# Three products of a pair in a row behind one wait for all parts, in an attention and gated-adapter kernel on eight cores

### Which function is being tuned?

```python
xn = layernorm(x)                       # x: (2, 1024, 512)
q = xn @ Wq + bq                        # 32 heads of 128
k = xn @ Wk + bk; v = xn @ Wv + bv      # 8 groups of 128, one for 4 heads of q
q, k = rope(q), rope(k)
probs = softmax(where(causal, q @ k.T / sqrt(128), min))
attn = (probs @ v) @ Wo + bo            # 4096 -> 512
base = xn @ W_base.T + b_base
moe = gated low-rank adapters of xn (8 experts, rank 16)
out = x + attn + base + 2 * moe
```

### What was edited?

The three helpers that each do one kind of matmul for a whole list of factors give way to one that does the three matmuls of a pair of factors in a row. Every unit waits for all its low parts (which are made after the high ones) ahead of its first matmul. `turn_prob` waits once for the whole half of the rows in place of once per row tile. Number and shapes of the matmuls stay, and so do the lists of steps of all engines and what the other engines do.

```diff
-            def high_products(to, factors, first=True):
-                for n, (lhs, rhs) in enumerate(factors):
-                    pe.matmul(to, lhs[HI], rhs[HI], start=first and n == 0, stop=False)
-
-            def rhs_low_products(to, factors):
-                for lhs, rhs in factors:
-                    pe.matmul(to, lhs[HI], rhs[LO], start=False, stop=False)
-
-            def lhs_low_products(to, factors, last=True):
-                for n, (lhs, rhs) in enumerate(factors):
-                    mm = pe.matmul(to, lhs[LO], rhs[HI], start=False,
-                                   stop=last and n == len(factors) - 1)
+            def product(to, lhs, rhs, first=True, last=True):
+                for n, (a, b) in enumerate(((HI, HI), (HI, LO), (LO, HI))):
+                    mm = pe.matmul(to, lhs[a], rhs[b], start=first and n == 0,
+                                   stop=last and n == 2)
                 return mm
...
                 if what == "k":
-                    factors = [(parts(wk_parts, k),
-                                parts(xnT, k, slice(half * CH, (half + 1) * CH)))
-                               for k in range(KT)]
-                    pe.wait_ge(wk_hi, g + 1)
-                    pe.wait_ge(x_hi, QT + TC * (half + 1))
-                    high_products(to, factors)
+                    pe.wait_ge(wk_lo, g + 1)
                     pe.wait_ge(x_lo, QT + TC * (half + 1))
-                    rhs_low_products(to, factors)
-                    pe.wait_ge(wk_lo, g + 1)
-                    mm = lhs_low_products(to, factors)
+                    for k in range(KT):
+                        mm = product(to, parts(wk_parts, k),
+                                     parts(xnT, k, slice(half * CH, (half + 1) * CH)),
+                                     first=k == 0, last=k == KT - 1)
                 else:
-                    load = 2 * g + half
+                    pe.wait_ge(x_lo, QT)
                     for n in range(2):
...
-                        pe.wait_ge(x_hi, QT)
-                        if u == 0 and n == 0:
-                            pe.wait_ge(wq0_hi, 1)
-                        else:
-                            pe.wait_ge(wq_hi, load + 1)
-                        high_products(head, factors)
-                        pe.wait_ge(x_lo, QT)
-                        rhs_low_products(head, factors)
                         if u == 0 and n == 0:
                             pe.wait_ge(wq0_lo, 1)
                         else:
-                            pe.wait_ge(wq_lo, load + 1)
-                        mm = lhs_low_products(head, factors)
+                            pe.wait_ge(wq_lo, 2 * g + half + 1)
+                        for k in range(KT):
+                            at = (n * KT + k) * D
+                            mm = product(to[:, n * SQ:(n + 1) * SQ],
...
             def score(n):
...
-                if t in (0, TC):
-                    pe.wait_ge(rot_hi, units)
+                if t == 0:
+                    pe.wait_ge(rot_lo, g * UNITS + 3)
...
             def turn_prob(c):
                 found, _ = blocks(c)
                 half = CHUNKS[c % NC][0]
+                pe.wait_ge(p_normed, c // NC * ST + (ST if half else TC))
                 to = take_bank("pt", c)
...
                     for t in range(first, TC * half + TC):
-                        pe.wait_ge(p_normed, c // NC * ST + t + 1)
...
             def attend(c):
...
-                pe.wait_ge(p_hi, c + 1)
+                pe.wait_ge(p_lo, c + 1)
```

More of the change, by code:

```diff
@@ L57 @@
 HI, LO = 0, 1
-PRODUCTS = 3
 ACT_NORM, DVE_NORM = 0, 1
@@ L1093, in project @@
                         else:
-                            pe.wait_ge(wq_lo, load + 1)
-                        mm = lhs_low_products(head, factors)
+                            pe.wait_ge(wq_lo, 2 * g + half + 1)
+                        for k in range(KT):
+                            at = (n * KT + k) * D
+                            mm = product(to[:, n * SQ:(n + 1) * SQ],
+                                         parts(wq_part(2 * g + half), slice(at, at + D)),
+                                         parts(xqT, k),
+                                         first=k == 0, last=k == KT - 1)
                 mm.then_inc(proj_done, 1)
@@ L1099, in project_v @@
                 to = take_bank("v", w)
+                pe.wait_ge(wv_lo, w // V_UNITS + 1)
+                if w < V_UNITS:
+                    pe.wait_ge(x_lo, QT + 2 * (w + 1))
                 for n in range(2):
                     t = 2 * (w % V_UNITS) + n
[L1102 to L1113, removed]
+                    for k in range(KT):
+                        mm = product(to[:, n * 2 * D:(n + 1) * 2 * D],
+                                     parts(xnT, k, slice(t * P, (t + 1) * P)),
+                                     parts(wv_parts, k), first=k == 0, last=k == KT - 1)
                 mm.then_inc(v_done, 1)
@@ L1117, in score @@
                 g, t = divmod(n, ST)
-                units = g * UNITS + (3 if t < TC else 4)
-                if t in (0, TC):
-                    pe.wait_ge(rot_hi, units)
+                if t == 0:
+                    pe.wait_ge(rot_lo, g * UNITS + 3)
                 if n == 0:
                     pe.wait_ge(x_lo, XT)
+                if t == TC:
+                    pe.wait_ge(rot_lo, g * UNITS + 4)
                 if n:
@@ L1130, in score @@
                     n_keys = min(n_keys, (t + 1) * P - at)
[L1131 to L1138, removed]
+                    mm = product(row[:, at // n_keys, :] if t == TC else row[:, at:at + n_keys],
+                                 parts(qT[:, g % 2], slice(t * P, (t + 1) * P)),
+                                 parts(kT[:, g % 2], slice(at, at + n_keys)))
                 mm.then_inc(scored, 1)
@@ L1157, in attend @@
                 h = 2 * g + half
-                if k in (0, EARLY) and h:
-                    pe.wait_ge(ctx_lo, h)
-                values = g // 2 * V_UNITS + 2 * (half + 1)
                 if k in (0, EARLY):
-                    pe.wait_ge(v_hi, values)
-                pe.wait_ge(p_hi, c + 1)
+                    pe.wait_ge(v_lo, g // 2 * V_UNITS + 2 * (half + 1))
+                    if h:
+                        pe.wait_ge(ctx_lo, h)
+                pe.wait_ge(p_lo, c + 1)
                 found, _ = blocks(c)
[L1165 to L1182, removed]
+                for j, first, at, n in found:
+                    queries = attended[:, :].rearrange("p (r q) -> p r q", r=RH)
+                    mm = product(queries[:, :, (first - TC * half) * RI:P],
+                                 parts(v[:, g // 2 % 2], j, slice(g % 2 * D, (g % 2 + 1) * D)),
+                                 parts(probT[:, c % PARTS], slice(at, at + n)),
+                                 first=j == 0, last=j == TC * half + TC - 1)
                 mm.then_inc(pv_done, 1)
@@ L1186, in project_out @@
                 g, r = divmod(n, RH)
[L1187 to L1193, removed]
-                pe.wait_ge(wo_lo, n + 1)
[L1195 to L1199, removed]
+                pe.wait_ge(ctx_lo, 2 * g + 2)
+                pe.wait_ge(wo_lo, n + 1)
+                for t in range(QT):
+                    mm = product(summed_out[:, t, :], parts(ctxT[:, t], slice(r * P, (r + 1) * P)),
+                                 parts(wo_parts[:, n % 2], slice(None)), first=n == 0, last=False)
                 mm.then_inc(out_done, 1)
@@ L1203, in project_last @@
                 t, r = divmod(n, RH)
+                pe.wait_ge(ctx_lo, 2 * GROUPS - 1 + t)
                 load, at = LAST_WO + r // 2, r % 2 * HID
[L1205 to L1210, removed]
@@ L1211, in project_last @@
                 pe.wait_ge(wq_lo, load + 1)
-                rhs_low_products(to, factors)
-                pe.wait_ge(ctx_lo, 2 * GROUPS - 1 + t)
-                lhs_low_products(to, factors, last=r == RH - 1).then_inc(last_done, 1)
+                product(summed_out[:, t, :], parts(ctxT[:, t], slice(r * P, (r + 1) * P)),
+                        parts(wq_part(load), slice(at, at + HID)), first=False,
+                        last=r == RH - 1).then_inc(last_done, 1)
             def gate_products(t):
-                to = take_bank("gate", t)[:, 0:NGATE]
@@ L1218, in gate_products @@
-                factors = [(parts(xqT, k, slice(t * P, (t + 1) * P)), parts(wv_parts, k))
-                           for k in range(KT)]
-                pe.wait_ge(wv_hi, GROUPS // 2 + 1)
-                high_products(to, factors)
+                to = take_bank("gate", t)
                 pe.wait_ge(wv_lo, GROUPS // 2 + 1)
-                rhs_low_products(to, factors)
-                lhs_low_products(to, factors).then_inc(gate_done, 1)
+                for k in range(KT):
+                    mm = product(to[:, 0:NGATE], parts(xqT, k, slice(t * P, (t + 1) * P)),
+                                 parts(wv_parts, k), first=k == 0, last=k == KT - 1)
```

(26 more changed lines are left out.)

### Where does the old version spend its time?

How to read it: one execution, slowest core, us unless ns; L and a number is a source line. 1 busy time by engine, 2 the same in 40 slices (tenths; PEclk the granted TensorE clock), 3 DMA queues, 4 the chain that set the end, 5 groups by cost and what they waited for, 6 DMA issues and landing times.

```text
span 353.0 us, 5948 instructions; the slowest of 8 cores (351.5 to 353.0 us)
## 1 busy us (share of the span) xinstructions
PE 336.0 (95%) x2113; PEld 303.3 (86%) x2113; DVE 267.8 (76%) x589; ACT 189.7 (54%) x378; POOL 199.7 (57%) x136
## 2 busy tenths in 40 slices
PE   0699998999999999999999999999999999999996
PEld 0689988898989898898989998998989998898884
DVE  3879689987896878686876878686977878667552
ACT  2586445636644645645544646645544746565550
POOL 0358677545773387817682477817681467833650
PEclk9999999999999999999999999999999999999999
DMA  7946102050440040051340040051230042007501
GB/s 170 325 110 216 63 0 89 2 175 7 148 121 0 2 145 6 0 181 32 116 121 0 3 149 3 0 180 52 98 119 2 2 149 91 29 2 205 95 0 59
DMA packets 12972, 28.84 MB, mean 82 GB/s; under 512 B 1552, under 2 KB 1808, under 8 KB 12944
## 3 DMA queue, kind: packets, MB, share of 16 engines
q1 hardware_dynamic: 12944, 28.47, 26.3%
HBM read 27.94 MB, written 0.52 MB: 81 GB/s over the span
## 4 chain that ended last, share of the span: by engine, by line
PE 90%; DVE 5%; DMA 2%; issue 1%; SPq 1%; POOL 0%; ACT 0%; DVEq 0%
PE ring L1036 13%; PE ring L1040 12%; PE ring L1032 12%; PE ring L1149 9%; PE attended L1040 5%; PE attended L1036 5%; PE summed_out L1032 5%; PE attended L1032 5%; PE summed_out L1040 5%; PE summed_out L1036 5%; PE scores L1032 5%; PE scores L1040 5%; PE scores L1036 5%; DMA crossed<-in_masks 2%; DVE crossed L835 2%; DVE rot L832 1%
## 5 line engine op out<-in xcount | busy, mean ns | idle before, releaser
L623 ACT ACTIVATE probT<-ring 128x512 fp32r<-128x512 f32 (+1 forms) x80 | 42.8, 546 | 68.4 <-PE ring L1149 67.8
L875 DVE TENSOR_TENSOR probT<-ring,probT 128x512 fp32r<-128x512 f32 (+1 forms) x80 | 49.9, 632 | 24.9 <-ACT probT L623 24.7
L570 POOL TENSOR_TENSOR rot<-rot,crossed 128x512 f32<-128x512 f32 x31 | 42.2, 1362 | 34.1 <-DVE crossed L835 34.1
L712 ACT ACTIVATE prob<-prob,row_max 128x128 f32<-128x128 f32 (+3 forms) x64 | 49.2, 769 | 18.5 <-DVE row_max L861 18.4
L541 POOL TENSOR_TENSOR wq_parts<-wq_raw,wq_parts 128x1024 fp32r<-128x1024 f32 x15 | 37.3, 2486 | 31.9 <-ACT wq_parts L623 31.9
L861 DVE CUSTOM_DVE_ANT_0 prob<-scores,mask 128x128 f32<-128x128 f32 (+3 forms) x64 | 47.1, 754 | 5.2 <-PE scores L1040 4.5
L541 POOL TENSOR_TENSOR wo_parts<-wo_raw,wo_parts 128x512 fp32r<-128x512 f32 x28 | 36.5, 1306 | 25.3 <-ACT wo_parts L623 25.3
L869 DVE TENSOR_SCALAR prob<-prob,row_inv 128x128 f32<-128x128 f32 (+3 forms) x64 | 43.6, 681 | 2.3
L1149 PE MATMUL ring<-ident,prob 128*128 128x128 f32 x288 | 42.1, 273 | 0.0
L1149 PEld LDWEIGHTS ring<-ident,prob 128*128 128x128 f32 x288 | 33.9, 140 | 3.6
L1032 PE MATMUL scores<-kT,qT 128*128 128x512 f32 (+3 forms) x96 | 34.8, 362 | 0.5 <-DVE row_max L861 0.5
(11 more groups left out here) (149 smaller groups left out, 789.8 us busy)
## 6 DMA issues: line engine op xcount, KB each, us to landing
wq_raw<-in_wq SPq DMA_DIRECT2D x14, 512.0 KB, 4.5
wo_raw<-in_wo SPq DMA_DIRECT2D x28, 256.0 KB, 3.4
prob<-in_x SPq DMA_DIRECT2D x4, 512.0 KB, 9.0
wk_raw<-in_wk SPq DMA_DIRECT2D x8, 256.0 KB, 3.3
wv_raw<-in_wv SPq DMA_DIRECT2D x4, 512.0 KB, 5.7
cos_sin<-in_tables SPq DMA_DIRECT2D x2, 512.0 KB, 7.2
wq_raw<-in_wbase SPq DMA_DIRECT2D x2, 512.0 KB, 4.2
wq_raw<-in_wo SPq DMA_DIRECT2D x2, 512.0 KB, 4.4
```

Source lines behind the costliest of these rows:

```text
L623: return act.activation(to, source, ACT.Copy)
L712: act.activation(prob_row(t), prob_row(t), ACT.Exp, bias=row_max[:, t:t + 1], scale=-1.0, accum_out=row_sum[:, t:t + 1]).then_inc(exp_done, 1)
L875: dve.tensor_tensor(probT[:, c % PARTS, LO, 0:n], bank("pt", c)[:, 0:n], probT[:, c % PARTS, HI, 0:n].bitcast(f32), ALU.subtract)\
```

### How long did it take before?

| | us |
|---|---|
| time, median of 3 runs | 355.43 (355.12 to 355.47) |
| the profiled execution's own time | 354.9 |
| its span, slowest core | 353.0 |
| PE (TensorE) busy | 336.0 |
| DVE (VectorE) busy | 267.8 |
| POOL (GpSimd) busy | 199.7 |
| ACT (ScalarE) busy | 189.7 |
| PE busy from 0 to 20 us | 8.47 |
| PE busy from 20 to 60 us | 37.68 |
| PE busy from 160 to 195 us | 35.00 |

### What did the forecast say?

The prediction took TensorE to bound the kernel, busy without a gap through the groups. It summed 1.25 us for q and 0.9 us for k to 2.15 us on top of 355.4, forecasting 357.5 us, range 356.0 to 359.0.

### Faster or slower?

Run time went up by 1.1%.

The changed kernel takes 358.88 us (median of 4 executions, 358.11 to 359.60) against 355.27 us of the kernel before on the same chip: ratio 1.0106, 95% interval 1.0092 to 1.0119 (the two medians alone divide to 1.0102). Executions in which a whole die showed a lower mean clock (372 to 395 us here) are left out of all times and ratios. The profiled execution took 359.6 us; its slowest core, core 7, spans 357.8 us, where the slowest of before spanned 353.0.

A forecast was written before the change was run, and what follows sets the result against it.

The forecast's parts named there:

- The order costs and brings nothing: In all units: doing the three kinds of product in a row should neither cost nor bring time, size nothing.
- The first q projection starts 1.25 us later, and this is passed on: At the start: q waits for GpSimd's low part of its weights, beginning about 15.25 us, not 13.98; the chain passes this on.
- 0.9 us of the first k projection move behind its wait: At the start: k's four high products, 0.23 us each, now also wait for VectorE's low parts of x, adding 0.9 us.
- The end adds 0.1 us at most: At the end of the kernel: waiting for low parts adds 0.1 us at most, outside the 2.15 us sum.
- The rival that it named: VectorE and TensorE idle time, 24 to 58 us, absorbs most delay; fewer waits help: about 355.0 us; chance within 0.2%: 0.12.

### Why was the prediction nearly right in the mechanism and too low in the sum?

Two terms of the prediction failed: the loss at the end, put at 0.1 us at most, was 0.7 us; and a loss of TensorE's clock in a lengthened idle time, put at nothing, came on six of 32 cores (four executions of eight).

**The main cause.** The change made the kernel 1.06% slower by the ratio, 358.88 us for 355.27, because units at the two ends of the kernel, where nothing behind takes a wait up, now wait for low parts before their first product instead of doing up to a third of their work in the meantime. With the first q and k projections alone put back the time was 356.32 us (ratio 1.0036); with the products with v of the last group and the last four projections out put back as well it was 356.09 us (1.0010). The 0.1% left is probably in the units behind the first k projection, before 55 us. In the groups between, from 52 to 277 us, the same units start 1.87 to 1.94 us later throughout on core 0: no loss there.

**"The order costs and brings nothing": right.** With the kinds grouped as before but all the waits of the changed kernel, the time was 358.46 us (1.0097), and the distances between units were those of the changed kernel within 0.09 us.

**"The first q projection starts 1.25 us later, and this is passed on": right, 0.1 us too low.** TensorE's idle time ahead of it went from 1.30 to 2.65 us, 1.35 more, since the low part is made of the high one by GpSimd in 1.28 us. With that unit alone put back the time was 357.10 us (1.0046), 2.1 us less by the ratios. The forecast read this from the record of the GpSimd instruction and from the chain of waits, which ran from the end of the q projection over VectorE's steps to the low parts that the first k projection needs; on core 0 it is 7.70 us from the end of the q projection to the first k product that reads low parts before, and 7.76 after.

**"0.9 us of the first k projection move behind its wait": right.** From the end of the q projection to the first v projection TensorE took 9.60 to 9.67 us before and 10.57 to 10.64 on the cores with full clock after: 0.97 us. With the first k projection alone put back the time was 357.59 us (1.0075), and the first scores stood 0.2 us further behind the first v projection, so undoing it brings less than it cost.

**"The end adds 0.1 us at most": wrong, it added 0.7.** This term of the sum was mis-sized, and the forecast gave no row for it. In the kernel before, the last chunk of probabilities had its low part done at 343.54 us and its product begun at 343.49, which alone would be about 0.1 us. The forecast passed over a projection out at 333 us whose high products began 0.16 us before the low part of its weights was done (with latencies, 0.3 us), over the product with v at 339 us, begun 0.1 us behind the low part in question, and over the wait of the last chunk behind those delays. By the starts on core 0 the three cost 0.3 to 0.4, 0.1 and 0.2 us, and nothing behind takes them up. With the first q and k projections as before, putting those units back too moved the start of the last projections from 344.95 to 344.11 us, against 344.13 before.

**The missing step: the clock.** The forecast counted the idle time ahead of the first k projection only as a delay. In the profiled execution three of eight cores lost TensorE's full clock at the end of that idle time of 1.57 us. On core 7 the granted clock was 0.58 and 0.56 in the windows from 28 to 32 us, and 0.50, the lower level, from 29 to 31; its twelve matmuls took 4.37 us, and those of core 0 2.85 us. The metric is the slowest of eight cores, so one such core is enough: three of four executions of the changed kernel had one (mean clock 0.995), at 359.60, 359.09 and 358.68 us; the one without took 358.11 us. With four thrown-away products in the idle time, no core fell in 32, and the time was 358.13 us (1.0089). But with only the order of the products put back, and the idle time as it is, one core in 32 fell, and the time was 358.46 us (1.0097). So a fall follows the idle time only now and then. That the idle time causes it is likely, from the cores whose matmuls had come to full pace equally late: three of three fell behind 1.57 us, none of seven behind 0.4 to 0.5. The Trainium skill, in "TensorE: Matmul & The Clock Gate", section "What's actually happening", says that the clock is passed at half or at full rate by how busy the array has been; the granted clock of these windows, 0.50 and 1.00, agrees. A longer idle time at the start should have made this a rival with its own price.

**The sum as it came out.** 1.35 for q, 0.97 for k and 0.7 for the end are 3.0 us, which makes 358.3 us of 355.27, near the execution without a slow clock. The median, 3.6 us above, holds 0.6 us more; by the ratio (1.0106 of 355.27 is 3.8 us) it is 0.8. The clock is the likeliest source, but its share isn't measured: the ratio with only the order put back, one core fallen, is 0.3 us lower, and that with the idle time filled, none fallen, 0.6 us. So 0.3 to 0.8 us is an estimate. The forecast was 2.15 us. The rival that it named, idle time of VectorE and TensorE between 24 and 58 us that takes the delay up, didn't happen: the idle time belongs to the same chain and moves with it (the wait of 1.1 us on VectorE's rotation at 58 us is 1.1 us long in both kernels).

### What carries over to other kernels?

A unit that starts on a part of its inputs and waits for the rest later hides work, here up to a third of its own, exactly where its engine has no other. In the full pipeline of this kernel that was worth nothing; at the first units and at the last ones it was worth the whole time of what it hid. So before waits are merged, list for each unit the landing of its last input against its start at both ends of the kernel, down to a tenth of a microsecond, and add these up. And where a wait of TensorE grows shortly behind the point at which its matmuls have come to full pace, price a possible fall of the clock too: on the slowest of many cores a fall on one of them counts in full.

### What did the runs show of the hardware?

- The pace of TensorE nearly doubled late in the first q projection or within the transposes behind it, at a different point on each core: from 0.21 to 0.12 us for a matmul of 256 columns, so that the 24 matmuls took 4.26 to 5.26 us in the kernel before. The granted clock read 1.00 in all these windows: at the start the column doesn't show the slow stretch. The Trainium skill, in "TensorE: Matmul & The Clock Gate", section "What's actually happening", calls the number of slow matmuls at a start variable from run to run; the lengths on core 0, 5.26, 4.80 and 4.77 us in three kernels, agree.
- Whether the clock was lost behind 1.57 us of idle time went with how late the pace had doubled. In the changed kernel three of three cores whose eight transposes behind the first q projection took 1.37 us or more lost it, and none of the other five. Of the 16 profiled cores of the kernels with only the order put back and with only the first q projection put back (idle time 0.85 to 1.57 us), whose transposes took 1.24 us at most, none did.
- High-by-high, high-by-low and low-by-high products in a row on one bank ran at the same pace as four of a kind in a row: twelve of 512 columns in 2.80 to 2.85 us at full clock, in either order.
